# Two ticks' rows in one transfer, and weight pieces moved ahead of them, in a state-space kernel on 8 cores

### Which function is being tuned?

```python
# L0_attn_x is (8, 1024, 128): one sequence of 1024 steps to a core
def _L0_attn_ref(...):
    u = silu(conv(x @ W_in.T))               # 256 channels
    d_in, Bm, Cm = split(u @ W_x.T)          # 16 states
    delta = softplus(d_in @ W_dt.T + b_dt)
    dA = exp(delta[..., None] * A)
    dBu = delta[..., None] * Bm[:, :, None, :] * u[..., None]
    def step(state, inp):                    # along time
        state = state * dA_t + dBu_t
        y_t = einsum('bdn,bn->bd', state, c_t)
    ...
x = x + ga * _L0_attn_ref(layernorm(x) modulated)
x = x + gb * _L0_ffn_ref(...)    # gated, two 512x512 hidden layers with gelu, then down to 128
x = x + ga * _L1_attn_ref(...)   # a gated linear recurrence in blocks of 16
x = x + gb * _L1_ffn_ref(...)    # 8 experts, the best 2 mixed
```

### Which lines change?

One transfer now fetches the rows of two neighbouring ticks (2 x 256 values to each partition) into one of 5 slots of twice the width, so the tensor in HBM is laid out as one long row with the ticks of a chunk side by side. A transfer waits until both ticks that used its slot have been read. TensorE spreads 2 rows instead of 3, and GpSimd takes tick 2. Four of the 14 weight pieces are fetched ahead of the first row, and the other ten stand between pairs, from tick 6 to tick 26. A `hot` multiplication has 256 columns instead of 512. The lists of all engines are written anew; of them the DMA queue's and the start of TensorE's are shown.

```diff
-SLOTS = 8
-
-NEAR = 3
+SLOTS = 5
+
+NEAR = 2
...
     "P": """
-hot.0*8 icen.0@5 modp@6 wcf.1@7 wcf.0@6 itr.0@5 dtf.1@7 conv.0.1@5 conv.0.0@7 dtf.0@6 bc.0@7 dt.0.0@6 dt.0.1@5
-mod2@7 c.0 icen.1@5 icen.2@6 hot.1*4 bsp.0@7 hot.2*7 itr.1@5 bsp.1@7 bsp.2@6 y0.0 icen.3@5 itr.2@7 conv.1.0@6
...
+hot.0*17 icen.0@5 hot.1*2 modp@6 wcf.1@7 wcf.0@6 itr.0@5 dtf.0@7 conv.0.0@5 conv.0.1@7 dtf.1@6 bc.0@7 dt.0.0@6
+dt.0.1@5 mod2@7 hot.2*1 icen.1@5 c.0 icen.3@6 hot.3*8 bsp.0@7 hot.4*10 bsp.1@7 icen.2@5 hot.5*10 itr.3@6 y0.0
...
     "D": """
-bout.0 b.3 b.4 b.5 b.6 b.7 b.8 b.9 b.10 getw12.0 b.11 getw12.1 b.12 geth1.0 bout.1 b.13 geth1.1 b.14 geth1.2
-b.15 geth1.3 b.16 geth2.0 b.17 geth2.1 b.18 geth2.2 b.19 geth2.3 b.20 getw3.0 b.21 getw3.1 b.22 getw3.2 b.23
-getw3.3 b.24 b.25 b.26 b.27 b.28 b.29 b.30 bout.2 b.31 b.32 b.33 b.34 b.35 b.36 b.37 b.38 b.39 b.40 bout.3
-b.41 b.42 b.43 b.44 b.45 b.46 b.47 b.48 b.49 b.50 b.51 b.52 b.53 b.54 b.55 b.56 b.57 b.58 b.59 b.60 b.61 b.62
-b.63 st.0 st.2 st.1 st.4 st.3 st.5
+getw12.0 getw12.1 geth1.0 geth1.1 bout.0 b.2 b.4 b.6 geth1.2 b.8 geth1.3 b.10 geth2.0 bout.1 b.12 geth2.1 b.14
+geth2.2 b.16 geth2.3 b.18 getw3.0 b.20 getw3.1 b.22 getw3.2 b.24 getw3.3 b.26 b.28 b.30 bout.2 b.32 b.34 b.36
+b.38 b.40 b.42 b.44 bout.3 b.46 b.48 b.50 b.52 b.54 b.56 b.58 b.60 b.62 st.1 st.2 st.0 st.3 st.4 st.5
 """
...
-        cold = sb("cold", [P, 512], BF16)
+        cold = sb("cold", [P, 256], BF16)
...
-        b_sb = sb("b_sb", [P, SLOTS, TMAX])
+        b_sb = sb("b_sb", [P, SLOTS, 2 * TMAX])
...
-        b_rows = nc.dram_tensor("b_rows", (NS, L), F32, kind="Internal").ap()
+        b_rows = nc.dram_tensor("b_rows", (1, NS * L), F32, kind="Internal").ap()
...
                     elif kind == "bout":
                         c = step[1]
                         sp.wait_ge(*done("bcf", c))
-                        sp.dma_start(cut(b_rows, c), cut(bcf[0:NS, :], c)).then_inc(b_rows_out[c], 16)
+                        t0, T = CHUNKS[c]
+                        rows = b_rows[0, NS * t0:NS * (t0 + T)].rearrange("(n t) -> n t", n=NS)
+                        sp.dma_start(rows, cut(bcf[0:NS, :], c)).then_inc(b_rows_out[c], 16)
                     elif kind == "b":
                         k = step[1]
                         c, n, t0, T = TICKS[k]
                         sp.wait_ge(b_rows_out[c], 16)
-                        if k - SLOTS >= NEAR:
-                            sp.wait_ge(*done("dbu", k - SLOTS))
-                        sp.dma_start(b_sb[:, k % SLOTS, 0:T], b_rows[n:n + 1, t0:t0 + T].to_broadcast([P, T])).then_inc(
-                            b_full[k % SLOTS], 16)
+
+                        for old in (k - 2 * SLOTS, k - 2 * SLOTS + 1):
+                            if old >= NEAR:
+                                sp.wait_ge(*done("dbu", old))
+                        at = NS * t0 + n * T
+                        slot = k // 2 % SLOTS
+                        sp.dma_start(b_sb[:, slot, 0:2 * T], b_rows[0:1, at:at + 2 * T].to_broadcast([P, 2 * T])).then_inc(
+                            b_full[slot], 16)
...
-                            last = nc.tensor.matmul(o, cold[:, 0:P], cold[:], start=True, stop=True)
+                            last = nc.tensor.matmul(o[:, 0:256], cold[:, 0:P], cold[:], start=True, stop=True)
...
-                        pool.wait_ge(b_full[k % SLOTS], 16 * (k // SLOTS + 1 - sum(q % SLOTS == k % SLOTS for q in range(NEAR))))
+                        pair, slot = k // 2, k // 2 % SLOTS
+                        pool.wait_ge(b_full[slot], 16 * sum(q % SLOTS == slot for q in range(NEAR // 2, pair + 1)))
                         if k >= RING:
                             pool.wait_ge(*done("prod", k - RING))
                             if k - RING + NS < NS * NC:
                                 pool.wait_ge(*done("car", k - RING + NS))
                         last = nc.gpsimd.tensor_tensor(state[:, k % RING, :, 0:T], du[:, :, t0:t0 + T],
-                                                       b_sb[:, k % SLOTS, None, 0:T].to_broadcast([P, ND, T]), ALU.mult)
+                                                       b_sb[:, slot, None, k % 2 * T:(k % 2 + 1) * T].to_broadcast([P, ND, T]), ALU.mult)
```

More of the change, by code:

```diff
@@ L67 @@
 PRODS = 3
-SLOTS = 8
-NEAR = 3
+SLOTS = 5
+NEAR = 2
 ORDERS = {
     "P": """
-hot.0*8 icen.0@5 modp@6 wcf.1@7 wcf.0@6 itr.0@5 dtf.1@7 conv.0.1@5 conv.0.0@7 dtf.0@6 bc.0@7 dt.0.0@6 dt.0.1@5
-mod2@7 c.0 icen.1@5 icen.2@6 hot.1*4 bsp.0@7 hot.2*7 itr.1@5 bsp.1@7 bsp.2@6 y0.0 icen.3@5 itr.2@7 conv.1.0@6
-conv.1.1@7 c.1 conv.2.1@5 c.2 bc.1@6 ys.0 c.3 ys.1 dt.1.0@5 itr.3@7 c.4 dt.1.1@6 ys.2 conv.3.0@7 c.5 ys.3
-conv.3.1@5 c.6 ys.4 ys.5 c.7*6 ys.6 c.8 ys.7 z.2.0@6 c.9*4 dt.3.1@7 c.10 bc.3@6 z.1.0@5 ys.8 c.11 dt.3.0@7
@@ new lines @@
+dt.0.1@5 mod2@7 hot.2*1 icen.1@5 c.0 icen.3@6 hot.3*8 bsp.0@7 hot.4*10 bsp.1@7 icen.2@5 hot.5*10 itr.3@6 y0.0
+itr.1@7 conv.1.0@7 itr.2@5 ys.0 outf@6 c.1 conv.1.1@5 z.2.0@6 c.2 ys.1 bc.1@5 c.3 dt.1.1@6 dt.1.0@7 c.4
+conv.3.0@5 c.5 ys.2 ys.3 conv.3.1@6 ys.4 c.6 conv.2.1@7 c.7 ys.5 ys.6 c.8 ys.7 dt.3.1@6 c.9 dt.3.0@7 c.10 ys.8
+bc.3@5 ys.9 c.11 conv.2.0@6 c.12 z.1.0@5 ys.10 c.13 z.0.0@7 ys.11 c.14 ys.12 z.3.0@5 c.15 ys.13 ys.14 c.16
+ys.15 dt.2.1@5 c.17 turn.0@7 bc.2@6 cen.0.0@7 y0.1 c.18*3 c.19*3 ys.17 dt.2.0@6 c.20 ys.18 tr.0.0@7 c.21*9
@@ new lines @@
+ys.19 cen.0.1@6 c.22*6 hot.6*14@5 c.23*6 ys.21 c.24*12 ys.22 tr.0.1@6 gate.0.1@6 c.25 ys.23 y0.2 c.26
+gate.0.0@7 gate.0.2@5 ys.25 c.27 gate.0.3@5 up.0.2@6 up.0.0@7 up.0.1@5 c.28 up.0.3@6 ys.26 ys.27 h1.0.2@6 c.29
+h1.0.1@5 c.30 h1.0.3@7 c.31 h1.0.0@5 ys.29 c.32 ys.30 ys.31 c.33 turn.1@5 h2.0.3@7 cen.1.0@5 c.34 h2.0.1@6
+c.35 ys.33 ys.34 c.36 h2.0.2@5 c.37 h2.0.0@6 c.38 tr.1.0@5 ys.35 ys.37 cen.1.1@5 c.39 ys.38 c.40*6 down.0@6
+cen.0.2@6 ys.39 c.41*4 tr.1.1@5 hot.7*9@7 c.42*6 tr.0.2@6 c.43*4 ys.41 cen.0.3@6 c.44*2 gate.1.0@5 y0.3 ys.42
@@ new lines @@
+c.45*4 ys.43 tr.0.3@6 c.46 gts.0@6 gate.1.2@7 ys.45 c.47 ys.46 c.48 gate.1.3@5 ys.47 gate.1.1@6 up.1.0@5 c.49
+up.1.1@7 turn.2@6 up.1.3@3 up.1.2@5 turn.3@7 ys.48 c.50 h1.1.0@5 cen.2.0@6 cen.3.0@7 c.51 h1.1.3@3 ys.49 c.52
+ys.50 h1.1.2@7 c.53 h1.1.1@6 tr.3.0@3 ys.51 c.54 ys.52 tr.2.0@6 ao.0@3 cen.3.1@5 ys.53 cen.2.1@6 h2.1.2@7
+cen.0.4@3 c.55 h2.1.1@5 c.56 tr.3.1@6 ys.54 ys.55 tr.0.4@3 c.57 h2.1.3@6 c.58 ys.56 ys.57 c.59 tr.2.1@3 ys.58
+lg.0@7 gate.2.1@3 c.60 h2.1.0@6 gate.2.2@7 gate.2.3@5 gate.2.0@3 ys.59 c.61 ys.60 up.2.1@5 up.2.2@7 up.2.0@3
@@ new lines @@
+ys.61 gate.3.3@5 c.62 up.2.3@7 down.1@6 h1.2.1@7 h1.2.0@3 h1.2.3@6 h1.2.2@7 gate.3.2@6 up.3.3@3 c.63 ys.62
+gate.3.1@7 up.3.1@0 cen.1.2@1 up.3.0@2 ys.63 h2.2.0@5 gate.3.0@7 turn.4@6 up.3.2@4 turn.5@0 h2.2.3@3 tr.1.2@1
+cen.5.0@0 cen.4.0@7 cen.1.3@1 h1.3.3@2 h1.3.0@3 h2.2.1@6 tr.5.0@3 h1.3.1@0 cen.5.1@3 h2.2.2@1 tr.1.3@7
+tr.4.0@5 h1.3.2@4 tr.5.1@7 gts.1@3 h2.3.0@4 cen.4.1@5 h2.3.2@2 down.2@6 gate.5.1@7 h2.3.1@1 gate.5.0@2
+tr.4.1@5 h2.3.3@6 e1.0.0@4 down.3@6 gate.5.3@1 gate.4.3@5 cen.2.2@3 gate.4.0@2 gate.4.2@7 cen.3.2@1 ao.1@6
@@ new lines @@
+gate.4.1@2 up.4.0@0 up.5.3@5 up.5.2@7 up.4.2@3 up.4.3@6 tr.2.2@1 tr.3.2@5 cen.1.4@2 gate.5.2@3 up.4.1@6
+up.5.0@0 up.5.1@5 cen.2.3@1 cen.3.3@3 h1.4.1@6 e1.0.1@0 h1.5.3@7 h1.4.3@6 tr.1.4@2 h1.5.2@5 h1.4.2@6 tr.2.3@3
+h1.4.0@1 sw.0@6 h1.5.0@3 gts.2@5 h1.5.1@2 h2.4.2@4 tr.3.3@1 lg.1@2 h2.5.0@7 gts.3@1 h2.4.3@4 h2.4.1@5 h2.4.0@3
+h2.5.1@0 ao.2@3 down.4@5 h2.5.3@0 cen.4.2@5 cen.2.4@3 h2.5.2@2 e1.1.0@4 tr.4.2@5 down.5@2 cen.4.3@5 tr.2.4@6
+ao.3@3 cen.5.2@2 e1.1.1@4 lg.2@3 tr.4.3@5 cen.3.4@6 sw.1@0 tr.5.2@2 gts.4@5 cen.5.3@2 cb.0@3 tr.5.3@2 e1.2.1@6
@@ L107 @@
+tr.3.4@4 gts.5@2 e1.2.0@5 e1.3.0@0 lg.3@4 ao.4@3 cb.1@1 cen.4.4@3 e1.3.1@4 ao.5@6 sw.2@5 hot.8*4@7 cen.5.4@6
+sw.3@0 tr.4.4@3 hot.9*6@7 lg.4@3 e1.4.0@1 tr.5.4@6 cb.3@0 lg.5@6 cb.2@5 e1.4.1@1 sw.4@6 e1.5.0@3 e1.5.1@4
+sw.5@3 cb.4@6 cb.5@3
 """,
     "A": """
-cond isq.0 wconv.1 imod.0 u.0.1 u.0.0 nega bch.0 bcf.0 bcm.0 sexp.0 sln.0 da.0.0 isq.1 da.0.1 isq.2 skip.0.1
-da.1.0 inrm.1 inrm.2 skip.0.0 imod.1 da.1.1 da.2.0 da.2.1 isq.3 imod.2 da.3.0 da.3.1 inrm.3 da.4.0 da.4.1
-u.1.1 u.1.0 u.2.1 da.5.0 da.5.1 bcf.1 da.6.0 da.6.1 bch.1 imod.3 da.7.0 da.7.1 ra.1.0 da.8.0 ra.1.1 da.8.1
@@ L112 @@
[L112 to L136, removed]
+cond isq.0 wconv.1 imod.0 u.0.0 u.0.1 bcf.0 bch.0 nega bcm.0 sexp.0 sln.0 da.0.0 isq.1 da.0.1 isq.3 inrm.1
@@ new lines @@
+da.1.0 da.1.1 skip.0.1 skip.0.0 inrm.3 isq.2 da.2.0 da.2.1 imod.1 da.3.0 da.3.1 inrm.2 da.4.0 da.4.1 imod.3
+imod.2 da.5.0 da.5.1 da.6.0 da.6.1 u.1.0 u.1.1 zs.2.0 da.7.0 da.7.1 bcf.1 da.8.0 da.8.1 bch.1 ra.1.0 ra.1.1
+da.9.0 da.9.1 da.10.0 sexp.1 da.10.1 bcm.1 sln.1 da.11.0 da.11.1 u.3.0 u.2.1 u.3.1 da.12.0 fd.1 da.12.1 ra.3.1
+da.13.0 da.13.1 ra.3.0 da.14.0 da.14.1 bcf.3 sexp.3 da.15.0 sln.3 skip.1.0 da.15.1 fx.16 da.16.0 da.16.1
+zs.1.0 bch.3 u.2.0 fx.17 zs.0.0 zs.3.0 da.17.0 da.17.1 fx.18 da.18.0 da.18.1 ygc.0 fx.21 da.19.0 fx.19 da.19.1
@@ new lines @@
+skip.1.1 da.20.0 fx.20 da.20.1 sq.0.0 bcf.2 da.21.0 da.21.1 ra.2.1 nrm.0.0 da.22.0 da.22.1 fx.22 ra.2.0
```

(21 more changed lines are left out.)

51 lines of the change are left out of this document (30 added, 21 removed).

### What does the profiler show before the change?

The page is one execution under the profiler, slowest core; times in us unless marked ns, Lnnn a source line. Parts: engine busy times, 40 slices in busy tenths (PEclk is TensorE's granted clock), DMA queues, the critical chain, the costliest instruction groups (busy, mean ns, idle before and its releaser), DMA issues. The chain is left out here.

```text
span 254.5 us, 5367 instructions; the slowest of 8 cores (243.9 to 254.5 us)
## 1 busy us (share of the span) xinstructions
PE 226.5 (89%) x1464; PEld 189.0 (74%) x1464; DVE 179.6 (71%) x350; ACT 200.5 (79%) x537; POOL 139.7 (55%) x202
## 2 busy tenths in 40 slices
...
DMA  5800227984646423312211430000000000000002
GB/s 100 291 0 17 72 69 168 152 176 136 145 112 125 88 32 80 72 50 72 67 41 40 46 85 23 0 1 1 3 0 3 4 0 0 3 3 22 0 4 62
DMA packets 13549, 15.03 MB, mean 59 GB/s; under 512 B 1680, under 2 KB 11984, under 8 KB 13520
## 3 DMA queue, kind: packets, MB, share of 16 engines
...
## 5 line engine op out<-in xcount | busy, mean ns | idle before, releaser
L979 POOL TENSOR_TENSOR state<-du,b_sb 128x512 f32<-128x512 f32 x61 | 77.4, 1280 | 21.0 <-DMA b_sb<-b_rows 9.2
L1125 DVE TENSOR_TENSOR_SCAN state<-bank,carry,state 128x512 f32<-128x512 f32 x48 | 60.6, 1276 | 6.3 <-ACT bank L843 5.1
L843 ACT ACTIVATE bank<-delta,neg_a 128x256 f32<-128x256 f32 (+1 forms) x128 | 56.6, 470 | 3.1 <-DVE state L1125 1.9
L1150 DVE TENSOR_TENSOR prod<-state,bank 128x512 f32<-128x512 f32 x64 | 43.0, 673 | 8.0 <-PE bank L603 5.4
L989 POOL TENSOR_TENSOR root<-ssq,minus_half 128x1 f32<-128x1 f32 (+1 forms) x30 | 17.9, 599 | 54.5 <-ACT xn L721 54.3
L717 ACT ACT_TABLE_LOAD x26 | 33.4, 1283 | 2.7 <-issue 2.2
L615 PE MATMUL bank<-ident,prod 128*128 128x128 f32 x224 | 32.6, 278 | 1.4 <-DVE prod L1150 1.4
L603 PE MATMUL bank<-bc,sel_c 128*128 128x256 bf16 x123 | 24.5, 279 | 9.7 <-DVE prod L1150 9.5
L502 PE MATMUL bank<-h,H 128*128 128x128 f32 (+1 forms) x192 | 31.3, 311 | 0.8 <-ACT g L877 0.4
L502 PE MATMUL bank<-g,H 128*128 128x128 f32 (+1 forms) x192 | 31.6, 312 | 0.1
L615 PEld LDWEIGHTS bank<-ident,prod 128*128 128x128 f32 x224 | 27.0, 144 | 4.1 <-DVE prod L1150 1.8
...
## 6 DMA issues: line engine op xcount, KB each, us to landing
b_sb<-b_rows SPq DMA_DIRECT2D x61, 128.0 KB, 5.6
H<-in_h SPq DMA_DIRECT2D x8, 256.0 KB, 9.3
...
W<-in_w SPq DMA_DIRECT2D x2, 256.0 KB, 15.5
x_in<-in_x SPq DMA_DIRECT2D x3, 128.0 KB, 7.1
out<-xr SPq DMA_DIRECT2D x2, 128.0 KB, 1.9
```

Source lines behind the costliest of these rows:

```text
L843: nc.scalar.activation(da_of(k, d), delta[:, d, t0:t0 + T], ACT.Exp, scale=neg_a[:, d * NS + n:d * NS + n + 1]).then_inc(mine(step), 1)
L979: last = nc.gpsimd.tensor_tensor(state[:, k % RING, :, 0:T], du[:, :, t0:t0 + T], b_sb[:, k % SLOTS, None, 0:T].to_broadcast([P, ND, T]), ...
L1125: last = nc.vector.tensor_tensor_scan(tile, bank[k % 2][:], tile, carry[:, n, 0:1] if c else 0.0, ALU.mult, ALU.add)
L1150: last = nc.vector.tensor_tensor(prod[:, k % PRODS, :, 0:T], state[:, k % RING, :, 0:T], c_of(k)[:, None, :].to_broadcast([P, ND, T]), ALU ...
```

### How long did it take before?

| | |
|---|---|
| time, median of 3 runs | 256.33 us (256.17 to 259.95) |
| profiled execution, its time | 256.2 us |
| profiled execution, span of the slowest core | 254.5 us |
| spans of cores 0 to 7 | 254.5, 246.6, 246.9, 252.3, 252.9, 246.7, 252.4, 243.9 us |
| mean granted clock of cores 0 to 7 | 0.973, 0.979, 0.986, 0.980, 0.966, 0.986, 0.973, 1.000 |
| busy on the slowest core | TensorE 226.5, ScalarE 200.5, VectorE 179.6, GpSimd 139.7 us |

### What was predicted before the run?

The prediction took late spread rows to bound the kernel between about 55 and 85 us: 256.3 less about 8 us of waits, plus about 1 us at the start, gives 249.3 us, 8 times in 10 between 245.0 and 254.5.

### Did it help?

Run time went down by 4.6%.

The changed kernel takes 245.4 us (median of 4 runs, 243.98 to 246.74) against 256.49 us; the ratio is 0.954, with a 95% interval of 0.943 to 0.964. The profiled execution took 244.36 us, and its slowest core has a span of 242.6 us (before 254.5). The spread between the cores shrank from 10.6 us (243.9 to 254.5) to 2.8 us (239.8 to 242.6).

What follows compares the result with a forecast made beforehand.

Steps and rivals of the forecast that it cites:

- The stretch that binds: Between about 55 and 85 us late spread rows of b hold up GpSimd, then VectorE's scan and TensorE, whose clock falls.
- The size of that term, 8 us: Middle of the run: nearly all waits for rows vanish, and the deep clock drop with them, saving about 8 us.
- Its reason, half the transfers and weights out of the way: DMA queue: half the row transfers at equal bytes, four weight pieces ahead; some 380 KB a tick becomes about 250 KB.
- Plus 1 us at the start: Start: GpSimd takes one more tick (1.28 us each) and the first pair lands later than a single row; about 1 us lost.
- New lists and fillers at zero: All engines' new orders and the fillers were put at zero effect on the time.
- The way to no gain: First pair behind 1 MB of weights, scans 3 to 4 us later, clock drop elsewhere costing 3 us: about 256 to 257 us.

### Why the prediction had the wait and its size, but not its reason, and missed the new lists

The measured cause, first. The gain of 11 us has two parts. The first, some 5.5 to 8 us, comes from where the rows of b lie in HBM. Before, neighbouring rows of a chunk were 4 KB apart, and transfers that read them landed up to 16.8 us after their issue; the change laid a chunk's rows side by side, and they land within 11.7 us and are waited for no more. With that layout alone in the kernel before, single rows and all else as it was, the time was 248.55 us, and with the rows merely 5 KB apart it was 248.63 us, against 254.14 us of the kernel before on the same chip. Against the 256.49 us of the kernel before at the main measurement the same step is 8 us. The second part, some 3 to 4 us, comes from the new lists, with the fillers and near ticks that go with them: on equal transfers they took the kernel from 248.65 to 244.82 us.

- **The stretch that binds: right, but not the whole of it.** GpSimd's wait for rows (9.2 us on the slowest core) held the scans between 55 and 85 us, and TensorE's clock fell to 0.50 behind it. After the change the wait is gone and the clock in that stretch is 1.00. In the same stretch ScalarE and GpSimd stood idle for another 4.1 and 2.4 us that no wait in the profile accounts for; that went too. Waits for rows alone don't order the cores: core 7 waited 3.1 us for rows and ended first, at 243.9 us, while core 1 waited 1.7 us and ended at 246.6.
- **The size of that term, 8 us: about right.** Three kernels with old lists and rows that arrive in time took 248.55, 248.63 and 248.65 us, 7.9 us under the 256.49 us of before, but two of them only 5.5 us under the kernel before measured beside them (254.14 us). A fourth, with pairs and the weight pieces ahead on old lists, took 251.44 us.
- **Its reason, half the transfers and weights out of the way: wrong.** Moving the weight pieces alone left waits of up to 9.2 us; putting them back in the changed kernel cost nothing (244.82 us). Fetching each pair by two transfers of 128 KB cost nothing either (245.16 us), while one transfer from rows 4 KB apart brought the waits back (5.3 us, 250.85 us). I counted bytes between rows, some 380 KB against 250 KB a tick, and passed over the one line of the diff that changes the shape of the tensor in HBM. The term came out near its size all the same, since the change brought the new layout along with the pairs: that is luck.
- **Plus 1 us at the start: not seen.** The first scan started at 22.7 to 27.7 us over the cores before and at 23.2 to 26.0 us after, on the mean at 25.0 and 24.5 us.
- **New lists and fillers at zero: the step that failed.** Behind the start of the last scan 563 multiplications are left in place of 597, and that stretch takes 72.5 us in place of 78.2 on every core. TensorE is its limit, busy for 74.5 of 78.2 us, so the work that now goes ahead of the last scan is saved nearly in full there. Part is paid back in the ticks: on cores at full clock, from the first scan to the last, 141.1 to 141.4 us with the old lists where no row was waited for, and 143.9 to 144.0 us with the new. On the shortest of such cores the net is 242.3 against 239.8 us of span. A slow core gains in another way: with the old lists and timely rows the clock fell somewhere between 85 and 145 us on 27 of 32 cores, and the ticks then took up to 144.3 us; with the new lists it fell there on none of 24. The medians of two such kernels on one chip, 248.65 and 244.82 us, differ by 3.8 us.
- **The way to no gain, weights ahead that delay the first pair and a new clock drop: didn't come.** The granted clock of the slowest core is 0.993, against 0.973, and the narrower fillers left no new drop behind 30 us.

The sum with the measured terms is 256.5 less 7.9 less 3.8, or 244.8 us; measured were 245.4. With the 5.5 us of the direct comparison it would be 247.2 us, so the first term is known to some 2.5 us only. By the ratio, 0.954 of 256.33 is 244.5 us, half a us under the range, which had no room for the lists.

The Trainium skill, "DMA: Bandwidth & Descriptors", section "Latency and other measured facts", says that copies between HBM tensors lose rate when each partition's row lies a large power of two from the next (207 GB/s at 512 KiB, 164 at 2 MiB, 103 at 4 MiB), that padding the 4 MiB by 4 KiB brought the full rate back, and that laying tiles out contiguously is the other way; it calls the mechanism an inference. The case here is another one, as all partitions of a transfer read the same row and the distance lies between rows. The runs agree in kind, at 4 KB: padding by 1 KB and laying the rows side by side both took the kernel from 254.14 us to 248.6.

Left open: why a distance of 4 KB is bad and one of 5 KB isn't, whether the 8 cores disturb each other there, what ScalarE and GpSimd stand idle for when no wait is shown, and how the second part divides between lists, fillers and near ticks, which weren't run apart. With the change's pairs laid 8 KB apart the kernel took 248.38 us, some 3 us more, though its slowest core waited for no row: there ScalarE and GpSimd stood idle for 3.7 and 3.6 us without a wait that the profile shows, TensorE was busy for 0.99 us in five, and its granted clock fell to 0.50 in the next five.
